# Second attention of a decoder kernel: order of the score work and use of its banks

**Profile.** How to read it: one execution, slowest core, us unless ns; L and a number is a source line. 1 busy time by engine, 2 the same in 40 slices (tenths; PEclk the granted TensorE clock), 3 DMA queues, 4 the chain that set the end, 5 groups by cost and what they waited for, 6 DMA issues and landing times. The chain is left out here.

```text
span 387.5 us, 10827 instructions
## 1 busy us (share of the span) xinstructions
PE 335.4 (87%) x3540; PEld 259.0 (67%) x3540; DVE 249.0 (64%) x797; ACT 221.8 (57%) x511; POOL 217.3 (56%) x405
## 2 busy tenths in 40 slices
PE   2785899999899999985788989899797999999992
PEld 1764678877778777874577777777553765666661
DVE  5643877877878778856456766776953159544444
ACT  1366388799999897685576666664452332222220
POOL 8668344788888887886743333321014354654551
PEclk9899599999999999999899999999998999999997
DMA  6857545444455453223242433430016320443311
GB/s 125 224 151 205 136 144 166 143 152 134 122 157 151 145 160 125 63 77 110 63 124 71 115 84 105 114 94 20 3 55 192 115 81 3 120 133 115 128 29 27
DMA packets 51003, 43.42 MB, mean 112 GB/s; under 512 B 20816, under 2 KB 42144, under 8 KB 50960
## 3 DMA queue, kind: packets, MB, share of 16 engines
q1 hardware_dynamic: 49920, 42.29, 37.3%
q0 software_dynamic: 512, 0.48, 0.9%
q10 hardware_dynamic: 528, 0.10, 0.1%
HBM read 32.24 MB, written 10.62 MB: 111 GB/s over the span
## 5 line engine op out<-in xcount | busy, mean ns | idle before, releaser
L641 POOL TENSOR_TENSOR stk<-stk 128x512 f32<-128x512 f32 x32 | 40.7, 1275 | 40.0 <-ACT stk L1319 36.6
L1448 DVE TENSOR_REDUCE top<-bank 128x4 bf16<-128x512 f32 x64 | 44.2, 690 | 26.9 <-PE bank L731 24.9
L1133 ACT ACTIVATE prob_t<-bank 128x512 f32<-128x512 f32 x64 | 38.1, 597 | 33.8 <-PE bank L747 32.9
L1430 DVE TENSOR_TENSOR bank<-bank,decay 128x512 f32<-128x512 f32 x64 | 44.4, 695 | 14.1 <-issue 13.8
L1685 DVE TENSOR_TENSOR stk<-bank,stk 128x512 f32<-128x512 f32 x32 | 22.1, 691 | 45.4 <-POOL stk L641 44.3
L1440 DVE TENSOR_REDUCE shift<-bank 128x4 bf16<-128x512 f32 x64 | 43.9, 685 | 11.2 <-issue 10.9
L1319 ACT ACTIVATE stk<-bank 128x512 f32<-128x512 f32 x32 | 19.0, 597 | 54.4 <-PE bank L1029 54.3
L476 POOL TENSOR_TENSOR rest<-pf,parts 128x512 f32<-128x512 f32 (+1 forms) x32 | 29.2, 913 | 36.0 <-ACT parts L1112 35.7
L1123 ACT ACTIVATE prob<-bank 128x512 f32<-128x512 f32 x64 | 39.3, 614 | 17.5 <-PE bank L710 16.9
L769 PE MATMUL bank<-prob_t,vmix 128*32 128x128 f32 x1024 | 42.7, 279 | 5.9 <-ACT pvs L1150 5.9
L482 POOL TENSOR_TENSOR parts<-rest,parts 128x512 bf16<-128x512 f32 (+1 forms) x32 | 29.2, 913 | 31.8 <-ACT parts L1116 31.8
(11 more groups left out here) (195 smaller groups left out, 766.6 us busy)
## 6 DMA issues: line engine op xcount, KB each, us to landing
stk<-parts_dram SPq DMA_DIRECT2D x48, 192.0 KB
stk<-shares_dram SPq DMA_DIRECT2D x64, 128.0 KB, 2.9
parts_dram<-parts SPq DMA_DIRECT2D x16, 384.0 KB, 2.8
stk<-parts_dram SPq DMA_DIRECT2D x48, 128.0 KB
stk<-parts_dram SPq DMA_DIRECT2D x48, 64.0 KB
parts_dram<-parts SPq DMA_DIRECT2D x16, 192.0 KB, 2.3
w<-in_L_ffn_w_dram SPq DMA_DIRECT2D x3, 512.0 KB, 6.5
x_tok<-in_x_dram SPq DMA_DIRECT2D x4, 256.0 KB, 6.1
```

Of the source, the lines that this page charges most:

```text
L641: pool.tensor_tensor(h1[kk % 2], sg[kk % 2], share[kk], ALU.mult).then_inc(weighted, 1)
L1133: act.activation(prob_t[g][:].rearrange("p h t -> p (h t)"), bank[2 + g % 2][:], ACT.Exp).then_inc(L2.exped, 1)
L1430: dve.tensor_tensor(at, at, decay[:].unsqueeze(1).broadcast_to([128, GH, S]), ALU.mult).then_inc(L1.picked, 1)
L1448: dve.tensor_reduce(top[:, b.par, GH * g:GH * g + GH], bank[0][:].rearrange("p (h t) -> p h t", h=GH), AX.X, ALU.max).then_inc(L2.maxed, 1)
```

**Timings so far.**

| What | Value |
|---|---|
| Median of 3 launches | 388.97 us (387.16 to 389.45) |
| Profiled execution, its own time | 389.25 us |
| Span of its trace | 387.5 us |
| Granted PE clock, mean | 0.967 |
| Busy over the span: PE, DVE, ACT, POOL | 335.4, 249.0, 221.8, 217.3 us |
| First and last start of the maximum (L1448, 64 times) | 175.0 and 277.9 us |
| First and last start of the transposed scores' subtraction (L747) | 184.3 and 283.7 us |
| Busy from 200 to 210 us: PE, PE weight load, DVE, ACT | 9.15, 7.56, 6.98, 7.06 us |
| Busy from 270 to 280 us (first half of the routing in it): PE, PE weight load, DVE, ACT | 7.38, 5.75, 9.16, 4.66 us |

**Reference program.**

```python
x = _layernorm(x + _L0_attn_ref(x, ...))
x = _layernorm(x + _L0_xattn_ref(x, ctx_1024, ctx_1024, ...))   # the change acts here
x = _layernorm(x + _L0_ffn_ref(x, ...))

def _L0_xattn_ref(query, key, value, Wq, bq, Wk, bk, Wv, bv, Wo, bo):
    ...
    energy = jnp.einsum('bhqd,bhkd->bhqk', Q, K) / jnp.sqrt(jnp.float32(HD))
    attn = jax.nn.softmax(energy, axis=-1)
    x = jnp.einsum('bhqk,bhkd->bhqd', attn, V)
    x = x.transpose(0, 2, 1, 3).reshape(b, -1, D)
    return x @ Wo.T + bo
```

**Change tried.**

`score2` and `maximum2` use banks 0 and 5 in turn, so that the scores of a unit wait for the maximum of the unit two before and not for that of the unit before. The weighted values stay in bank 4, and their form by token goes to bank 7, beside the output product. All that follows the maximum (`score_t`, exponential, weighing, division, output, residual, norm) is moved up by one slot on all engines: it lags by two units behind `score2`, where it was six. There is one slot fewer, and the steps of the routing's first half are moved up by one slot too. On POOL `values2` comes before `remainder`. The number and size of the products, reductions and copies are the same.

```diff
+        N_BANK = (0, 5)
             def slot2(b):                                        # POOL
-                if b.back(5).live:
-                    power(L2, b.back(5), 0, 4, 1, TAIL2)
+                if b.back(4).live:
+                    power(L2, b.back(4), 0, 4, 1, TAIL2)
+                if b.back(1).live:
+                    values2(b.back(1))
                 if b.back(-3).live:
                     remainder(L2, b.back(-3))
-                if b.back(1).live:
-                    values2(b.back(1))
...
             def score2(b, g):                                    # PE
-                if not isinstance(u, int) or u >= 1:
-                    pe.wait_ge(L2.maxed, u)
+                if not isinstance(u, int) or u >= 2:
+                    pe.wait_ge(L2.maxed, u - 1)
                 for j in range(GH):
-                    m = pe.matmul(bank[0][:, 128 * j:128 * j + 128], ...
+                    m = pe.matmul(bank[N_BANK[g % 2]][:, 128 * j:128 * j + 128], ...
...
             def weigh(L, b, m):
-                at = 4 if L is L1 else 4 + b.par
                 pe.wait_ge(done, b.n * NG + 2 * m + 2)
                 if m == 0:
                     pe.wait_ge(L.v_ready, b.n + 1)
-                    if L is L1:
-                        if not isinstance(b.n, int) or b.n >= 1:
-                            pe.wait_ge(L1.pv_ev, b.n)
-                    elif not isinstance(b.n, int) or b.n >= 2:
-                        pe.wait_ge(L2.normed, b.n - 1)
-                    else:
+                    if not isinstance(b.n, int) or b.n >= 1:
+                        pe.wait_ge(L.pv_ev, b.n)
+                    elif L is L2:
                         pe.wait_ge(L1.pv_ev, NB)
-                        pe.wait_ge(L1.picked, NG * NB)
...
-                        w = pe.matmul(bank[at][32 * j:32 * j + 32, 128 * m:128 * m + 128],
+                        w = pe.matmul(bank[4][32 * j:32 * j + 32, 128 * m:128 * m + 128],
             def to_tokens(L, b):
                 pe.wait_ge(L.pv_ev, b.n + 1)
-                at = 4 + b.par
-                if L is L1:
-                    at = 7
-                    if not isinstance(b.n, int) or b.n >= 1:
-                        pe.wait_ge(L1.tail, b.n * TAIL1 - TAIL1 + 1)
+                steps = TAIL1 if L is L1 else TAIL2
+                if not isinstance(b.n, int) or b.n >= 1:
+                    pe.wait_ge(L.tail, b.n * steps - steps + 1)
+                elif L is L2:
+                    pe.wait_ge(L1.tail, (NB - 1) * TAIL1 + 1)
                 for m in range(NM):
-                    t = pe.transpose(bank[at][:, 256 + 128 * m:384 + 128 * m], pvs[:, m, :], ident[:])
+                    t = pe.transpose(bank[7][:, 256 + 128 * m:384 + 128 * m], pvs[:, m, :], ident[:])
...
             def unit2(bb, g):                                    # PE; ACT and DVE in the same way
-                tb = bb.back(2)
+                tb = bb.back(1)
...
-                if g == 1 and bb.back(4).live:
-                    turn_out(L2, bb.back(4), TAIL2)
-                if g == 2 and bb.back(4).live:
-                    out_product(L2, bb.back(4), xw_t[:, 3, :])
-                if g == 3 and bb.back(3).live:
-                    to_tokens(L2, bb.back(3))
+                if g == 1 and bb.back(3).live:
+                    turn_out(L2, bb.back(3), TAIL2)
+                if g == 2 and bb.back(3).live:
+                    out_product(L2, bb.back(3), xw_t[:, 3, :])
+                if g == 3 and bb.back(2).live:
+                    to_tokens(L2, bb.back(2))
...
+                    if (n, g) == (NB + 2, 0):                    # PE, in the slots shared with the first attention
+                        pe.wait_ge(L1.turned_ev, NG * NB)
...
-            pe.wait_ge(L1.turned_ev, NG * NB)
             slot2(slot_batch(2))
...
-            for n in range(4, 12):
+            for n in range(4, 11):
                 slot2(slot_batch(n))
-            for n in range(12, NB + 3):
+            for n in range(11, NB + 2):
                 slot2(slot_batch(n))
                 route_first(n)
...
                 with nc.allow_low_precision(reason="the shift cancels"):    # DVE, maximum2
                     dve.tensor_reduce(top[:, b.par, GH * g:GH * g + GH],
-                                      bank[0][:].rearrange("p (h t) -> p h t", h=GH),
+                                      bank[N_BANK[g % 2]][:].rearrange("p (h t) -> p h t", h=GH),
                                       AX.X, ALU.max).then_inc(L2.maxed, 1)
...
-                o = bank[4 + b.par][:, 256:512].rearrange("p (h r) -> p h r", r=16)   # DVE, divide
+                o = bank[7][:, 256:512].rearrange("p (h r) -> p h r", r=16)
```

More of the change, by code:

```diff
@@ L631, in _ @@
                     slot2(Batch2(q, 0).back(-i4))
-            for n in range(13, NB + 4):
+            for n in range(13, NB + 3):
                 slot2(slot_batch(n))
@@ L650, in chunk @@
                     if isinstance(c, int) and (c, kk) == (0, 0):
-                        slot2(slot_batch(NB + 4))
+                        slot2(slot_batch(NB + 3))
                     if kk == 3 and (not isinstance(c, int) or c >= 1):
@@ L727, in score2 @@
                     pe.wait_ge(L2.stacked[b.buf], b.quad * L2.stack_step + L2.stack_step)
-                if not isinstance(u, int) or u >= 1:
-                    pe.wait_ge(L2.maxed, u)
+                if not isinstance(u, int) or u >= 2:
+                    pe.wait_ge(L2.maxed, u - 1)
                 for j in range(GH):
-                    m = pe.matmul(bank[0][:, 128 * j:128 * j + 128], stk2[b.buf][:, 0, head(g, j), :],
+                    m = pe.matmul(bank[N_BANK[g % 2]][:, 128 * j:128 * j + 128], stk2[b.buf][:, 0, head(g, j), :],
                                   stk2[b.buf][:, 1, head(g, j), :], start=True, stop=True)
@@ L970, in route_first @@
             def route_first(n):
-                if n == 12:
+                if n == 11:
                     pe.wait_ge(turn1_ev, 4)
@@ L975, in route_first @@
                     turn_chunk(x2, 0, 1, turn2)
-                if n == 13:
+                if n == 12:
                     pe.wait_ge(turn2_ev, 1)
@@ L979, in route_first @@
                     turn_chunk(x2, 1, 1, turn2)
-                if n == 14:
+                if n == 13:
                     pe.wait_ge(turn2_ev, 2)
                     logits(0, NB // 2, 1)
-                if n == 17:
+                if n == 16:
                     turn_shares(0, 1)
@@ L1058, in route_second @@
                 if (c, kk) == (0, 0):
-                    slot2(slot_batch(NB + 3))
+                    slot2(slot_batch(NB + 2))
                 if (c, kk) == (0, 2):
@@ L1148, in take_pv @@
                     act.wait_ge(L1.o_tok, NB)
-                at = 4 if L is L1 else 4 + b.par
-                act.copy(pvs[:].rearrange("p m t -> p (m t)"), bank[at][:, 0:256]).then_inc(L.pv_ev, 1)
+                act.copy(pvs[:].rearrange("p m t -> p (m t)"), bank[4][:, 0:256]).then_inc(L.pv_ev, 1)
             def take_out(L, b):
@@ L1201, in unit2 @@
             def unit2(bb, g):
-                if bb.back(2).live:
-                    exponent2(bb.back(2), g)
+                if bb.back(1).live:
+                    exponent2(bb.back(1), g)
                 if g == 0 and bb.back(-3).live:
                     take_projection(L2, bb.back(-3), False)
-                if isinstance(bb.n, int) and (bb.n, g) == (15, 0):
+                if isinstance(bb.n, int) and (bb.n, g) == (14, 0):
                     route_exponent(0, NB // 2, 2)
@@ L1209, in unit2 @@
                     high(L2, bb.back(-3), False)
[L1210 to L1213, removed]
+                if g == 1 and bb.back(3).live:
+                    take_out(L2, bb.back(3))
+                if g == 2 and bb.back(2).live:
+                    take_pv(L2, bb.back(2))
                 if g == 3 and bb.back(-3).live:
@@ L1280, in route_first @@
             def route_first(n):
-                if n in (12, 13):
-                    take_chunk(n - 12, 1, turn2, turn2_ev)
-                if n == 17:
+                if n in (11, 12):
+                    take_chunk(n - 11, 1, turn2, turn2_ev)
+                if n == 16:
                     take_shares(0, 1)
@@ L1306, in _ @@
             take_chunk(3, 1, turn1, turn1_ev)
[L1307 to L1310, removed]
+            for n in range(4, NB + 2):
                 slot2(slot_batch(n))
@@ L1564, in unit2 @@
                 n = bb.n if isinstance(bb.n, int) else None
-                if g == 3 and bb.back(4).live:
-                    residual(L2, bb.back(4), TAIL2)
+                if g == 3 and bb.back(3).live:
+                    residual(L2, bb.back(3), TAIL2)
                 sb_, sg_ = unit_back(bb.back(1), g, -2)
@@ L1569, in unit2 @@
                     maximum2(sb_, sg_)
[L1570 to L1573, removed]
+                if g == 0 and bb.back(3).live:
+                    divide(L2, bb.back(3))
```

(11 more changed lines are left out.)

**Predicted.** It took TensorE, waiting on the single score bank in the second attention, as the bound. The bank's 14.6 us less 2 (routing), 2.4 (values copy) and 1.5 (bank 7) gave 8.7 us, so 380.3 us, range 374 to 387 us.

**Outcome.** New time over old: 0.9751, so faster.

The changed kernel takes 380.31 us in the median of 4 launches, against 388.32 us for the kernel before beside it. The ratio is 0.9751, with a 95% interval of 0.9707 to 0.9796, so it is faster by 2.0 to 2.9%. One launch of the changed kernel, of 385.65 us, was slow; the ratio leaves it out and the median doesn't, so the ratio isn't the quotient of the two medians, here and in the experiments. The profiled execution took 380.63 us, its span is 378.8 us, and its mean granted PE clock 0.961.

The account below looks back on a forecast made before the run.

Parts of the forecast that it names:

- The main cause: Middle of second attention: TensorE waits for VectorE's maximum on the single score bank, 9.1 us from 200 to 260 us.
- The worth of the bank: Second attention: the second bank takes 0.23 us of wait off each of 64 units, 14.6 us in all.
- The slot that goes away brings little of its own: Second attention: the removed slot's products only move into other slots, where TensorE is full; no gain of its own priced.
- The routing's part: During the routing's first half VectorE is busy 9.16 of 10 us; TensorE's waits stay, costing some 2 of 14.6 us.
- The copy of the values: Values in one bank: a batch's first weighing waits for ScalarE's copy of the batch before, 0.15 us on 16 batches, 2.4 us.
- the shared bank 7: Form by token shares bank 7 and waits for the residual, VectorE one unit behind: 1 to 2 us, 1.5 in the sum.
- the second term: The wait for the residual in bank 7, put at 1 to 2 us.
- The other side: Lag-two chain plus bank 4 and 7 waits, 0.5 us per unit pair: about 392 us; slower by over 1%: chance 0.10.

**Why the prediction was right in its time and not in all its terms.**

The forecast was 380.3 us, faster, and the kernel took 380.31 us. That closeness is in part luck: terms missed in opposite directions. In what follows the time from the first score of the second attention to the first product of the experts is called the sum. It was 112.61 us before and 102.90 us after. Its middle is a steady stretch, from the subtraction of the maximum for the 13th of the 64 units to that for the 49th, and its late part, the last 15 units, runs beside the first half of the routing.

**The main cause held.** The forecast named the single bank of the untransposed scores: TensorE couldn't write a unit's scores before VectorE had taken the maximum of the unit before. This is the main cause of the measured outcome. With the second bank added and nothing else (the lag of six kept, the values already in shared banks) the sum fell by 7.5 us, from 114.26 to 106.76 us. With it taken away from the changed kernel the sum rose by 7.8 us, to 110.72 us, and the ratio to the kernel before from 0.975 to 0.991. The Trainium skill, page "Perfetto Trace Analysis", section "Optimizing Tensor Performance", says that independent groups of products should rotate through PSUM banks, so that the emptying of one overlaps the products of the next. The trace agrees: of TensorE's 9.1 us of waits for the maximum from 200 to 260 us none is left.

**The worth of the bank was put too high.** The forecast took 0.23 us for each unit, and so 14.6 us over 64 units. In the 36 units of the steady stretch the gain was 55.16 - 48.96 = 6.2 us, or 0.17 us for each. The waits listed in a view aren't recovered in full: a slot of four units had 0.9 us of them (9.1 us in 60 us) and became shorter by 0.7 us. TensorE is busy without a break in the new steady stretch (30.00 us of the 30 from 200 to 230), so another limit, its own products, was met first. Which of them hold the other 0.2 us wasn't isolated. The 28 units outside the steady stretch were given the same price and brought far less: 7.5 - 6.1 = 1.4 us together at the lag of six.

**"The slot that goes away brings little of its own" was the step that failed.** The argument was that its products only move into slots where TensorE is full. That is true in the steady stretch, where lag six and lag two take the same (49.06 and 48.96 us). It is false in the slots shared with the first attention. From 170 to 190 us TensorE was busy for 7.11 and 6.06 us of each 10 in the kernel before, and for 7.60 and 9.15 us in the changed one, at a mean clock of 0.88 and 0.89 in the second 10 us. The first subtraction of the maximum stands 9.6 us behind the first score with two banks and lag six, and 6.2 us behind it with lag two. With both kernels at two banks the lag of two takes 3.9 us off the sum (106.76 to 102.90 us). In a second launch of the changed kernel, in which the granted clock didn't fall in the shared slots, the sum was 101.35 us; with lag six the clock fell there and also, to a mean of 0.93, in the last 15 units, so at one clock the lag may be worth less than either difference. With one bank the lag takes 3.5 us off the sum. The edit that sets the lag also holds the slot less, the routing's steps one slot earlier and the new order on GpSimd, and no run parts these.

**The routing's part.** The forecast left 2 us of the 14.6 unearned while VectorE is nearly full. At the lag of the changed kernel the second bank made the last 15 units 1.9 us shorter (25.97 to 24.04 us), where 15 x 0.23 = 3.4 us had been counted; so some 1.5 us were unearned, near the forecast. The kernel with one bank had a granted clock of 0.93 there, against 1.00, so the size isn't sure, and at lag six no gain shows (23.63 and 24.46 us, with a clock of 0.93 in the second). That these 15 units take 24.04 us after and 22.94 us before doesn't say that the bank lost time: with the smaller lag four more units of scores and maxima fall among them, 2.7 us of VectorE's time. That VectorE is the limit there was right. With eight of its short operations left out of the routing's first half the last 15 units took 21.93 us, 2.1 us less. Moving VectorE's residual ahead of the routing's stage instead, to spare TensorE waits of 3.7 us, moved the waits and left 23.97 us.

**The copy of the values and the shared bank 7.** The forecast put 0.15 us on each batch for the copy, 2.4 us, and 1 to 2 us on the wait for the residual in bank 7. With these two edits alone the steady stretch didn't move (55.15 against 55.16 us): ScalarE and VectorE are done in time. Together they made the sum 1.6 us longer, all of it while the routing runs and at the hand-over to the experts; the ratio of the kernel's time was 1.0043 (1.0000 to 1.0086). TensorE's waits from 250 to 292 us in that kernel were 1.2 us for the residual and 0.4 us for the copy. So the second term was right in size, and the first was nearly nothing.

Set side by side, the forecast's 14.6 - 2 - 2.4 - 1.5 = 8.7 us had 7.5 us from the bank and 3.9 us from the lag, less 1.6 us for the shared banks: 9.7 us of the sum. In the other order of edits the lag had 3.5 us and the bank 7.8 us. The attention began 0.7 us later, so the experts began 9.0 us earlier, and the span became 8.7 us shorter. The bank was over-priced, the lag wasn't priced, and the two misses met.

**The other side** was a chain of scores, maximum, subtraction and exponential at a lag of two that eats the gain, about 392 us. It didn't come: the steady stretch is as short with lag two as with lag six.

**What to carry to other kernels.**

Before a wait is multiplied by the number of units, cut the stage into stretches with different limits, and price each from its own rows; here one stage held a stretch bound by a bank, one with an idle TensorE and one bound by VectorE. Work that is moved, not removed, was worth nothing here where its engine was full, and something where the engine idled, so look at the slots into which it moves. A wait that vanishes from a view proves little: a stretch between two fixed pieces of work that has become shorter proves more, and it is a finer measure than the time of the launch. Check first that the stretch holds the same work in both kernels. A change of lag moves work across the cuts; then only the sum compares.

**What the runs showed of the hardware.**

The stretches repeat far better than the launches: in two launches of the changed kernel the steady stretch, the last 15 units and the way from there to the experts agree within 0.01 us (48.96 and 48.97, 24.04 and 24.03, 4.19 and 4.19 us), while the times of its launches lie between 375.93 and 386.58 us.

A wait of TensorE of 2.0 us was followed in one launch by a granted clock of 0.50, which is the level of 1.2 GHz, and in another launch of the same kernel by no fall at all; the stretch around it took 25.71 and 24.16 us. So some 1.5 us between two launches of this kernel can be the clock's alone. With two banks and lag six it fell from 272 to 276 us, to 0.58 and 0.57, behind a wait of 1.6 us; in both launches of the changed kernel it stayed at 1.00 behind waits of up to 1.7 us in the same stage.

The Trainium skill, page "TensorE: Matmul & The Clock Gate", section "HAM oscillation — how this bites in real kernels", tells of a matmul kernel in which the wait for a transfer in each round of its loop brings the clock down again. A fall behind a wait is also what the first launch shows (0.50 after 2.0 us); the second, with the same wait and 1.00, shows that the wait alone doesn't decide it.
